# A GpSimd memset and a wait for it between items of gathers, in four stages of a four-layer graph network

## What was changed

In each of the four stages two tiles of 128x768 floats are added, which nothing reads, and a semaphore. After the four gathers of an item GpSimd clears one of the two tiles and waits until the clearing has ended; then it goes on to the next item (in final_edges: to the scatter of the item 15 back).

```diff
+PAUSE = 768
@@ attention_scores
+        idle = [sb(f"idle{v}", [P, PAUSE]) for v in range(2)]
+        rested = sem("rested")
@@
                     c = 4 * q + j
                     pool.indirect_dma_start(xs[u][:, j, :], None, T["t12"][0:EP + N],
                                             bass.IndirectOffsetOnAxis(K["idx_a"][:, c:c + 1], 0)).then_inc(gathered[u], 16)
+                pool.memset(idle[q % 2][:], 0.0).then_inc(rested, 1)
+                pool.wait_ge(rested, q + 1)
@@ gcn_first, gcn_second: the same four lines
```

## What the kernel has to compute

```python
# layer 2, attention: a score for every edge
e = jnp.sum(Q[receiver] * K[sender], axis=-1) * scale
# layer 3, two graph convolutions
def _gcn_layer(x, src, dst, norm, W, b, num_nodes):
    h = x @ W
    msg = h[src] * norm[:, None]
    out = jax.ops.segment_sum(msg, dst, num_segments=num_nodes)
    return out + b
x = jax.nn.relu(_gcn_layer(x, src, dst, norm, W0, b0, num_nodes))
x = jax.nn.relu(_gcn_layer(x, src, dst, norm, W1, b1, num_nodes))
# layer 4: messages of the edges (m0 to m3 from the sender's features and w), summed by receiver
ss = xs[senders]
vv = xv[senders]
msg_s = jax.ops.segment_sum(mid_s, receivers, num_segments=num_nodes)
msg_v = jax.ops.segment_sum(mid_v, receivers, num_segments=num_nodes)
# around every layer
x = _layernorm(x + layer(x), axis=-1)
```

## Baseline

| what | value |
|---|---|
| time, median of 3 (lowest to highest) | 5377.33 us (5371.0 to 5379.91) |
| profiled execution, span from first to last instruction | 7055.5 us |
| GpSimd (POOL) busy in it | 3894.2 us, 55% |
| VectorE (DVE), TensorE (PE), ScalarE (ACT) busy | 48%, 47%, 38% |
| all 3,528 indirect DMAs (nine lines of 392), GpSimd busy on them | 3455.6 us |
| idle just before them, ended by "issue" | 1048.4 us |
| stage spans: attention_scores, gcn_first, gcn_second | 640, 582, 585 us |
| stage span: final_edges | 1304 us |

### Profiler output for the unedited kernel

How to read it: one execution, slowest core, us unless ns; L and a number is a source line. 1 busy time by engine, 2 the same in 40 slices (tenths; PEclk the granted TensorE clock), 3 DMA queues, 4 the chain that set the end, 5 groups by cost and what they waited for, 6 DMA issues and landing times. The chain is left out here.

```text
span 7055.5 us, 74540 instructions
## 1 busy us (share of the span) xinstructions
PE 3322.2 (47%) x15690; PEld 2583.9 (37%) x15690; DVE 3367.5 (48%) x11850; ACT 2684.3 (38%) x6869; POOL 3894.2 (55%) x3733
## 2 busy tenths in 40 slices
PE   2544444211453111664656656466666645444444
PEld 2434444100332001443555546444544433333332
DVE  5684445200587001775722239633356645445445
ACT  0015555100684112884822216522234443333333
POOL 5656666677102775004855547666666655555555
PEclk9555555555897555887977778777766667666777
DMA  2236666311573111674555558666655642222222
GB/s 67 65 104 194 203 202 204 51 26 32 177 249 115 33 27 52 223 224 134 196 159 162 163 166 288 199 178 173 178 163 171 179 125 83 75 74 78 73 76 67
DMA packets 846207, 953.69 MB, mean 135 GB/s; under 512 B 161164, under 2 KB 570097, under 8 KB 845827
## 3 DMA queue, kind: packets, MB, share of 16 engines
q1 hardware_dynamic: 730304, 765.68, 34.1%
q0 software_dynamic: 112896, 179.36, 11.6%
q10 hardware_dynamic: 2882, 7.36, 0.3%
HBM read 534.20 MB, written 423.34 MB: 136 GB/s over the span
## 5 line engine op out<-in xcount | busy, mean ns | idle before, releaser
L1222 PE MATMUL gsm_hp<-kept_w,gsm_zT 128*128 128x128 f32 x1568 | 275.5, 329 | 960.7 <-ACT gsm_zT L1088 779.7
L1030 POOL DMA_INDIRECT t_alpha<-gsm_raw,gsm_edge_idx x392 | 405.5, 1035 | 577.5 <-DVE gsm_raw L1199 448.2
L2097 POOL DMA_INDIRECT out_dram<-mss_o,kept_scat_idx x392 | 392.5, 1001 | 392.3 <-ACT mss_o L1428 267.9
L1222 PEld LDWEIGHTS gsm_hp<-kept_w,gsm_zT 128*128 128x128 f32 x1568 | 232.8, 228 | 1015.0 <-ACT gsm_zT L1088 831.6
L534 POOL DMA_INDIRECT sort_xd<-in_x_dram,kept_dst_idx x392 | 380.8, 971 | 307.1 <-remote 159.7
L1549 POOL DMA_INDIRECT asc_xs<-t_t,kept_idx_a x392 | 369.8, 943 | 285.8 <-DVE asc_scores L1643 165.9
L1961 POOL DMA_INDIRECT gs_xs<-t_z,kept_idx_a x392 | 392.7, 1002 | 210.8 <-issue 108.8
L1851 POOL DMA_INDIRECT gs_xs<-t_t,kept_idx_b x392 | 369.8, 943 | 227.2 <-issue 105.6
L2105 POOL DMA_INDIRECT mss_xs<-t_x,kept_idx_a x392 | 377.2, 962 | 168.1 <-issue 118.7
L1022 POOL DMA_INDIRECT gsm_raw<-t_al,kept_idx_b x392 | 390.3, 996 | 138.7 <-issue 133.4
L764 PE MATMUL sort_sps<-kept_wa,sort_xdT 128*128 128x4 f32 x784 | 221.0, 352 | 507.5 <-ACT sort_xsT L788 361.8
(11 more groups left out here) (536 smaller groups left out, 11322.3 us busy)
## 6 DMA issues: line engine op xcount, KB each, us to landing
t_t<-sort_o SPq DMA_DIRECT2D x66, 792.0 KB
t_x<-gsm_o SPq DMA_DIRECT2D x196, 264.0 KB
sort_x<-in_x_dram SPq DMA_DIRECT2D x66, 768.0 KB
gsm_x<-t_t SPq DMA_DIRECT2D x196, 256.0 KB
t_z<-gsm_z SPq DMA_DIRECT2D x196, 256.0 KB
out_dram<-gsm_o SPq DMA_DIRECT2D x196, 256.0 KB
t_t<-l_o SPq DMA_DIRECT2D x49, 528.0 KB
t_xsrc<-asc_xs SPq DMA_DIRECT2D x98, 264.0 KB
```

Source lines behind the costliest of these rows:

```text
L1030: pool.indirect_dma_start(T["alpha"], bass.IndirectOffsetOnAxis(edge_idx[:, c:c + 1], 0), raw[:, c, :], None).then_inc(scattered[u], 16)
L1222: mm = pe.matmul(hp[u % 2][:, j, :], zT[u][:, j, :], K["w1"][:], start=True, stop=True)
L2097: pool.indirect_dma_start(T["out"], bass.IndirectOffsetOnAxis(K["scat_idx"][:, c:c + 1], 0), o[u][:, j, :], None, bounds_check=N - 1, oob_ ...
```

## On the chip

The edit cost 6.3% of the run time.

With the change the kernel takes 5716.65 us (median of 4 runs, 5713.93 to 5720.52), against 5374.86 us for the kernel before in the same comparison: a ratio of 1.0633, 95% interval 1.062 to 1.0646, or 341.8 us more.

What follows compares the result with a forecast made beforehand. The prediction took GpSimd's own issuing to pace the gather stages: 0.84 to 1.04 us an item makes 330 to 410 us, less about a quarter 280 us more than 5377 us, so 5655 us, range 5430 to 5760 us.

Steps and rivals of the forecast that it cites:

- GpSimd sets the pace: Four stages: GpSimd's own issuing paces the gathers; all indirect DMAs make 4504 us, leaving 873 us for everything else.
- waits for turned buffers: First convolution: in the profiled execution GpSimd also waits between some items for these buffers; no separate size given.
- The clearing was put at 0.74 us: Each of 392 items: the added 128x768 memset takes about 0.74 us, by the two memsets seen.
- The wait was given 0.1 to 0.3 us: Each item: waiting for the memset exposes a little of what otherwise overlaps, making 0.84 to 1.04 us an item.
- the quarter taken off for waits that remain: Mostly final_edges and the convolutions' fuller DMA queues: remaining waits absorb about a quarter of 330 to 410 us, leaving 280 us.
- The rival by which the time would not rise: Timed runs still wait for buffers, 3.54 us every second scores item; memset fills idle time, about 5375 us; within 0.2%: 0.11.

## Afterwards

### Why the direction and the range held and the expected absorption did not

The main cause of the slowdown is that GpSimd's own instruction stream sets the pace of the four stages, and the change lengthens it. A second profile of the unchanged kernel, of 5379.8 us, has GpSimd idle in these stages, once they have started, almost only in the 0.30 us between one indirect DMA and the next; waits on other engines and transfers come to under 10 us. Of the 341.8 us that were measured, 4 x 74.0 = 296 us are the clearings, 55.1 us are scatters that start later behind the wait (their idle time rose from 119.4 to 174.5 us), and by the two profiles shorter gaps before the gathers and small changes of duration give back about 13 us.

Point by point:

- That GpSimd sets the pace was argued from the total: the indirect DMAs with the fixed gaps between them already make 4504 us, too much for the first profile's waits to be in a run of 5377 us. This held: the second profile has the same 0.30 us gaps and hardly any of those waits. For the first convolution the prediction named waits for turned buffers, which GpSimd waits for by the kernel; the first profile's row names transfers (37.1 and 35.3 us). Either way they are gone in the second profile.
- The clearing was put at 0.74 us by two other memsets; it took 0.755 us.
- The wait was given 0.1 to 0.3 us at every item, so 0.84 to 1.04 us an item. The average is 0.87 us (341.8 / 392), but no stage has it, so that the sum over all items fits is in part luck: the three stages with gathers alone pay 71.0, 71.0 and 64.7 us, 0.66 to 0.72 us an item, for the 0.27 us behind the clearing stands in place of a 0.30 us gap; final_edges pays 129.1 us, 1.32 us an item, since a scatter starts 0.84 us behind the wait. With the clearing moved behind the scatters in final_edges alone, so that a gather follows each wait, the kernel took 5658.95 us, 57.7 us less. With 8 columns cleared in place of 768 it still took 100.1 us more than before, and the scatters' idle time was the same 174.5 us: this part does not depend on how much is cleared. Some 10 of the 55.1 us are seven longer gaps, of 1.72 to 2.02 us, at every eleventh item, whose cause stays open; they are absent without the change and where the wait is for one clearing back.
- The step that failed is the quarter taken off for waits that remain, "most of all in final_edges, where the wait before the scatters is the longest", and for the convolutions' DMA queues. Nothing was absorbed to speak of: the convolutions paid 71.0 and 64.7 us for clearings of 74.0 us each, and final_edges paid most. The 267.9 us of waiting that this step leant on belonged to the 7055.5 us execution; in the second profile they are 1.2 us. The prediction had itself said that most of these waits must be gone, and then took part of them back; without that step its sum was 330 to 410 us, which holds the 341.8 us. So 5655 us was 62 us low, inside the range.
- The rival by which the time would not rise, with the memset filling time in which GpSimd stands idle anyway, needed 3.54 us of waiting every second item in the scores. In the second profile the scores have 6.4 us of such waiting in all.

That the wait has a price beside the clearing was measured directly: with the same clearings, but waiting each time for the one of the item before, the kernel took 5619.64 us, 97 us less than the change, and the next DMA started 0.17 us behind the clearing, gather or scatter. What changes with the wait is how far GpSimd's queue runs ahead. Each scatter has a MOVE, a short register instruction, on the queue ahead of it; the first scatter of an item starts 15.6 us behind its MOVE in the unchanged kernel (median), 11.0 us when waiting one clearing back, and 0.81 us with the change, where the MOVE comes only as the clearing ends. The Trainium skill, GPSIMD Engine Reference, Instruction dispatch, says that an instruction's completion holds back what waits on its semaphore, not the next instruction of the engine. The trace fits: the next DMA starts 0.27 or 0.84 us behind the clearing with the wait on it, and 0.17 us without; a start before the clearing's end is in neither trace.

What slowed the execution of the first profile is not known; almost only its waits grew, as GpSimd was busy 3894.2 us in it and 3854.2 us in the second, and a gather of the scores took 0.94 us in both.

### What to carry to other kernels

Where the profiled execution is far longer than the timed runs, first add up an engine's busy time and fixed gaps and hold the sum against the timed runs: waits that do not fit in are not to be counted on as slack. On an engine that issues back to back, added work costs its length, less what it saves of the gap before the next instruction (here 392 clearings of 296 us cost 243.9 us without a wait on themselves); a wait for its own last instruction costs beside it the start of whatever stands next, so look at that instruction before placing one. If a pause must stand there, put it ahead of the instruction that starts fastest, here a gather and not a scatter.

### What the runs showed of the hardware

- Behind a wait for the clearing just issued a scatter starts after 0.84 us, a gather after 0.27 us. In the kernel only the scatter has a bounds check; whether that makes the difference was not tried. Without the wait the MOVE of an item's first scatter ran 15.6 us ahead of it (median), some twelve indirect DMAs.
- A memset on GpSimd started at once behind an indirect DMA (0.0 us idle), where the next indirect DMA needs 0.30 us. Little of that gap can be spent on other work: behind the clearing 0.27 us are left with the wait on it, and 0.17 us with the wait for the one before. So a clearing of 0.12 us with its wait made the stages of the scores and of the first convolution 9.6 and 9.7 us longer, by the rows 12 us busy, less about 3 us of gaps.
- Between 128x8 and 128x768 the memset went from 122 to 755 ns.
- Gathers of the second convolution took longer at times, up to 1.4 or 1.5 us against a median of 0.94, in every run; they were 5.5 us less in all with the change (381.5 to 376.0), which is most of why this stage paid 64.7 us and not 71. Why was not tried; in the profile with the wait one clearing back they were 381.9 us.
- The Trainium skill, Perfetto Trace Analysis, GPSIMD Engine Instruction, advises to time GpSimd's instructions by the spacing of their starts and not by their durations. Here a gather's duration of 0.94 us leaves out the 0.30 us of gap that its spacing of 1.25 us holds, and the clearing, 0.755 us long, made the spacing of the items in the scores only 0.72 us longer (71.0 us over 98 items).
